# The causal mask of the by-query scores: from a TensorE matmul to the VectorE maximum

### Which function is being tuned?

```python
scores = jnp.einsum('bhqd,bhkd->bhqk', q, k) / jnp.sqrt(hd)
causal = jnp.tril(jnp.ones((S, S), dtype=bool))
scores = jnp.where(causal, scores, -jnp.inf)
attn = jax.nn.softmax(scores, axis=-1)
out = jnp.einsum('bhqk,bhkd->bhqd', attn, v)
```

### What does the change do?

TensorE's mask matmul of the by-query scores is dropped. VectorE handles the diagonal block of each head on its own: one `tensor_tensor_reduce` adds the mask tile to the 128 columns, writes the sum back to PSUM in place, and writes the maximum of the sum. The blocks before the diagonal (none for query tile 0) keep a plain `tensor_reduce`, into a second small tile, which aliases part of `logit`; once per group the two are combined by a maximum. The by-key scores are as they were.

```diff
+        mx_before = logit[:, 0:2, :]
...
-                    nc.vector.tensor_reduce(mx[:, g % 2, :].rearrange("p (j i) -> p j i", j=HG)[:, j0:j0 + n, i], a_view(c), AX.X,
-                                            ALU.max).then_inc(a_max[l], 1)
+                    w = (i + 1) * P
+                    if i > 0:
+                        nc.vector.tensor_reduce(mx_before[:, g % 2, :].rearrange("p (j i) -> p j i", j=HG)[:, j0:j0 + n, i],
+                                                a_view(c)[:, :, 0:w - P], AX.X, ALU.max)
+                    for j in range(n):
+                        at = (j0 + j) * TB + i
+                        last = nc.vector.tensor_tensor_reduce(a_view(c)[:, j, w - P:w], a_view(c)[:, j, w - P:w], causal_b, 1.0, -3e38,
+                                                              ALU.add, ALU.max, mx[:, g % 2, at:at + 1])
+                    last.then_inc(a_max[l], 1)

                 def split_maxima(g):
                     dve.wait_ge(a_max[l], NA * (g + 1))
+                    later = [m[:, g % 2, :].rearrange("p (j i) -> p j i", j=HG)[:, :, 1:TB] for m in (mx, mx_before)]
+                    link(nc.vector.tensor_tensor(later[0], later[0], later[1], ALU.max))
...
-                        nc.tensor.matmul(dst[:, j, :], qr[u][0:SROWS, hl, i * P:(i + 1) * P],
-                                         kr[u][0:SROWS, hl, 0:w], start=True, stop=False)
-
-                        last = nc.tensor.matmul(dst[:, j, w - P:w], ident_b, causal_b, start=False, stop=True)
+                        last = nc.tensor.matmul(dst[:, j, :], qr[u][0:SROWS, hl, i * P:(i + 1) * P],
+                                                kr[u][0:SROWS, hl, 0:w], start=True, stop=True)
```

### What did one profiled run look like?

How to read it: one execution, slowest core, us unless ns; L and a number is a source line. 1 busy time by engine, 2 the same in 40 slices (tenths; PEclk the granted TensorE clock), 3 DMA queues, 4 the chain that set the end, 5 groups by cost and what they waited for, 6 DMA issues and landing times.

```text
span 643.2 us, 9621 instructions
## 1 busy us (share of the span) xinstructions
PE 507.5 (79%) x3124; PEld 333.3 (52%) x3124; DVE 362.3 (56%) x831; ACT 241.7 (38%) x530; POOL 229.3 (36%) x233
## 2 busy tenths in 40 slices
PE   4878879997749992257889798744699999999960
PEld 3454546555437981135446465444456666666640
DVE  3539687544652332484977863489754444444425
ACT  1415556652112331030456465423344444444430
POOL 2213022001042424522301700050457777777650
PEclk9979899989567997595989999965799999999995
DMA  8687152162144432278543903450134454444436
GB/s 291 89 100 98 13 127 41 48 260 105 49 137 143 125 99 82 82 93 111 111 48 50 279 36 136 196 234 33 50 58 77 81 83 74 80 78 79 66 45 199
DMA packets 35136, 67.31 MB, mean 105 GB/s; under 512 B 6900, under 2 KB 27844, under 8 KB 34200
## 3 DMA queue, kind: packets, MB, share of 16 engines
q0 software_dynamic: 14496, 31.08, 27.1%
q1 hardware_dynamic: 20312, 35.64, 18.2%
q10 hardware_dynamic: 288, 0.05, 0.0%
HBM read 38.93 MB, written 14.96 MB: 84 GB/s over the span
## 4 chain that ended last, share of the span: by engine, by line
PE 60%; DVE 17%; DMA 11%; issue 5%; ACT 3%; POOL 3%; SPq 1%; POOLq 0%; DVEq 0%; ACTq 0%
PE bank L1619 15%; PE bank L1640 9%; PE bank L1484 5%; PE bank L1454 4%; DVE mx L1034 4%; DMA big<-mT 4%; PE bank L1434 4%; PE bank L1601 2%; PE bank L1372 2%; PE bank L1628 2%; PE bank L1616 2%; PE bank L1587 2%; PE bank L1404 2%; PE bank L1410 2%; PE bank L1357 2%
## 5 line engine op out<-in xcount | busy, mean ns | idle before, releaser
L1034 DVE TENSOR_REDUCE mx<-bank 128x4 f32<-128x512 f32 (+2 forms) x96 | 97.9, 1040 | 41.2 <-PE bank L1437 40.7
L755 ACT ACTIVATE ptm<-bank 128x512 f32<-128x512 f32 x160 | 92.5, 597 | 61.0 <-PE bank L1457 57.9
L1619 PE MATMUL bank<-big,ptm 128*128 x280 | 110.7, 519 | 0.0
L629 POOL DMA_INDIRECT ptm<-token_rows,token x70 | 69.1, 987 | 91.5 <-DVE token L1239 47.9
L638 POOL DMA_INDIRECT sums<-ptm,token x47 | 74.4, 1583 | 31.3 <-ACT ptm L832 29.6
L1434 PE MATMUL bank<-big 96*128 96x128 bf16 (+3 forms) x256 | 64.3, 317 | 22.3 <-DMA big<-parts 15.5
L431 POOL DMA_DIRECT2D big<-parts x72 | 38.8, 546 | 120.8 <-DVE parts L960 70.7
L1454 PE MATMUL bank<-big 98*128 98x128 bf16 (+3 forms) x256 | 67.5, 308 | 12.2 <-DMA big<-mT 7.5
L1640 PE MATMUL bank<-big,ptm 128*128 (+1 forms) x280 | 72.6, 382 | 0.0
L1619 PEld LDWEIGHTS bank<-big,ptm 128*128 128x128 f32 x280 | 51.9, 200 | 25.7 <-issue 23.2
L1285 DVE TENSOR_SCALAR tok<-bank 128x256 f32<-128x256 f32 x47 | 20.0, 425 | 78.4 <-PE bank L1619 78.4
(11 more groups left out here) (177 smaller groups left out, 819.7 us busy)
## 6 DMA issues: line engine op xcount, KB each, us to landing
big<-parts POOLq DMA_DIRECT2D x72, 128.0 KB, 5.8
big<-in_moe_dram SPq DMA_DIRECT2D x1, 6144.0 KB, 19.2
big<-in_moe_dram POOLq DMA_DIRECT2D x1, 4096.0 KB, 16.2
big<-in_moe_dram SPq DMA_DIRECT2D x1, 3456.0 KB, 11.2
big<-parts SPq DMA_DIRECT2D x24, 128.0 KB, 5.3
results<-ptm SPq DMA_DIRECT2D x23, 128.0 KB, 1.7
sums<-zeros SPq DMA_DIRECT2D x2, 1152.0 KB, 7.5
modbc<-modulation_rows SPq DMA_DIRECT2D x2, 1024.0 KB, 9.8
```

What stands on the lines that cost most here:

```text
L629: nc.gpsimd.indirect_dma_start(out=xt[:, i % 4, :], out_offset=None, in_=xs[l][:, :], in_offset=bass.IndirectOffsetOnAxis(ap=token[:, i:i ...
L755: nc.scalar.activation(dst, src, ACT.Exp).then_inc(b_exp[l], 1)
L1034: nc.vector.tensor_reduce(mx[:, g % 2, :].rearrange("p (j i) -> p j i", j=HG)[:, j0:j0 + n, i], a_view(c), AX.X, ALU.max).then_inc(a_max[l ...
L1619: last = nc.tensor.matmul(dst, xtT[:, off % 2, k, :], moe_w1(l, k, e), start=False, stop=(k == KD - 1))
```

### What were the times without the change?

| | |
|---|---|
| device time, median of 3 | 645.85 us (645.57 to 646.22) |
| span of the profiled execution | 643.2 us |
| TensorE matmul busy | 507.5 us (79%), 3124 instructions |
| VectorE (DVE) busy | 362.3 us (56%), 831 instructions |
| ScalarE (ACT) busy | 241.7 us (38%) |
| GpSimd (POOL) busy | 229.3 us (36%) |
| maxima, L1034, VectorE | x96, 97.9 us busy |
| mask matmuls by query, L1437, TensorE | x256, 52.6 us busy |

### Faster or slower?

Change in run time: +1.6%.

The changed kernel takes 654.36 us (median of 4 runs, 651.97 to 655.9), the kernel before 645.71 us (4 runs, 644.08 to 646.22). The ratio is 1.0159, 95% interval 1.0124 to 1.0195: it is slower by about 1.6%.

What follows compares the result with a forecast made beforehand. The prediction took VectorE to bind the attention loop at 9.8 us per group. With +7 us from about ten steady groups and +9 us from six others, it forecast 661 us, 8 times in 10 between 646 and 687.

Steps and rivals of the forecast that it cites:

- That it would be slower, and through VectorE: Attention loop of both layers: VectorE becomes the engine that binds and the kernel gets slower, chance 0.82.
- TensorE's 0.9 us per group: Attention loop: dropping 16 mask matmuls of 0.06 us each saves TensorE about 0.9 us per group, leaving some 8.8.
- VectorE's sum: Per group: fused instructions add 4.6 us, reductions shrink 6.2 to 4.0, small maximum adds 0.2; net 2.6 more, 9.8 total.
- Steady groups: Attention loop: about ten steady groups at 10.3 to 10.5 us each instead of 9.68, +7 us in all.
- The other groups: Six groups at layers' starts and around the projections' split: most of 2.6 us each, less their waits, +9 us.
- The way to the other side: Attention loop: fused instructions 0.2 us apart, VectorE within its idle 2.5 us, kernel about 639 us; chance of faster 0.13.

### Why the prediction had the right side and overshot

**The main cause.** VectorE had 2.5 us to spare per group of heads and was given 1.7 us more work (7.16 to 8.88 us occupied per steady group). The sum did not exceed its spare time, but the spare time lies in pieces tied to an order: TensorE may write a chunk's scores only when the maximum of the chunk two before it has been read from the same bank. Longer maxima turned into waits of TensorE for them, which in the first layer's attention rose from 3.5 to 13.5 us. In a steady group TensorE did not wait for the maxima at all before, and 0.9 us after the change; its own pace without the mask matmuls is 9.07 us, and 9.07 + 0.9 comes to about the 10.02 us that were measured. In other groups, after longer waits close together (1.94 and 0.86 us), TensorE's clock was also granted at the lower level. That VectorE's load is the cause, the runs show: VectorE's added work with TensorE's mask matmuls kept took 656.25 us (ratio 1.0189); dropping those matmuls with VectorE's work untouched took 638.38 us (0.9896); both together 654.36 us (1.0159). Shortening each fused instruction from 128 to 64 columns, with nothing else in the order changed, brought it to 642.79 us (0.9971). That the two banks are what ties the order together is read from the trace and the program; no run had more banks.

**That it would be slower, and through VectorE:** right. The forecast was 661 us, 646 to 687; measured 654.36.

**TensorE's 0.9 us per group.** That each mask matmul holds TensorE for 0.06 us was right as an upper bound. With only the mask matmuls dropped and VectorE's work left as it was, a group shrank from 9.68 to 9.07 us, by 0.6 and not 0.9, though TensorE waited for nobody; with VectorE loaded, dropping them gave only 0.24 (10.26 to 10.02). The 8.8 us in which TensorE alone was to turn a group were not reached in any run. Where the missing 0.3 us went was not found.

**VectorE's sum was mis-sized.** The forecast took 7.2 us for VectorE's work before, 0.29 us for a fused instruction of 128 columns, 2.6 us more per group and 9.8 us in all, and made VectorE the engine that binds, above the old period "even without an idle moment". Measured: 1.7 us more, 8.9 in all, and 1.14 us still idle in each steady group. VectorE did come to set the pace of these groups, but together with a stretch of 3.1 us of TensorE in each, and not by being full. The step of the sum that failed is that durations were added where distances of starts count. In the timeline of the changed kernel:

```profile
73.05 0.33 DVE L1041 CUSTOM_DVE_ANT_0 bank<-bank,constb 128x128 f32<-128x128 f32 x1
73.30 0.14 DVE L1041 DVE_READ_ACCUMULATOR2_ANT mx<- 128x1 f32 x1
73.30 0.33 DVE L1041 CUSTOM_DVE_ANT_0 bank<-bank,constb 128x128 f32<-128x128 f32 x1
```

The fused instruction has a mean duration of 0.31 us and its readout 0.14, and yet the next one starts after 0.25, at the same moment as the readout. The first instruction of a row is followed after 0.20 to 0.22, so the 16 of a steady group take 3.7 us where 4.6 were reckoned, and that is the whole of the 0.9 us between the forecast 2.6 and the measured 1.7. The price of the readout, named as unknown, was small: the fused form costs 0.05 us more than a plain maximum of the same 128 columns, which start 0.20 us apart. The Trainium skill, page "VectorE: DVE Perf Modes", section "Two Vector instructions with no wait between them", says that an operation which also writes out its accumulator is two instructions, the main one and an accumulator read; the trace agrees, with 256 more instructions than the source has.

**Steady groups.** Forecast were about ten of them at 10.3 to 10.5 us each, +7 us in all; measured 10.02. There are also far fewer of them: of the fourteen steps from one group's last maximum step to the next, seven per layer, only four took 10.02 us in the changed kernel (and 9.62 or 9.68 before). They lost 1.4 us in all. So this term of the sum was too large by a factor of five, in the number of groups above all.

**The other groups.** Forecast were +9 us for six groups, at the starts of the layers and where the projections are split. The steps measured were, in us (the second layer's attention starts at about 295 us in the kernel before, not at 325):

| step | 1 | 2 | 3 | 4 | 5 | 6 | 7 |
|---|---|---|---|---|---|---|---|
| first layer, before | 10.95 | 7.34 | 13.76 | 11.27 | 11.94 | 9.68 | 9.68 |
| first layer, changed | 13.16 | 9.48 | 11.90 | 14.25 | 13.47 | 10.02 | 10.02 |
| second layer, before | 10.95 | 7.34 | 14.08 | 9.62 | 12.69 | 12.69 | 9.68 |
| second layer, changed | 13.14 | 8.10 | 13.44 | 10.02 | 15.18 | 10.89 | 10.02 |

The fourteen steps together took 11.4 us longer, and the ten that are not steady account for 10.0 of it. That this is near the forecast 9 is in part luck, since things that the forecast had not sized pulled in opposite directions. It took off "the waits they had" without a number, and it had no term for the clock or for GpSimd.

- The third step of the first layer became shorter. TensorE had waited there for the DMA of the transposed maxima before, 2.4 of the 4.8 us that went from the list of waits in that layer.
- The clock: the fourth and fifth step of the first layer and the third and fifth of the second each hold a batch of 24 value products at the lower level, 2.48 to 2.79 us instead of 1.50, 4.75 us more in all.
- In the second layer two additions of GpSimd on 128x1024 fp32 (2.3 us each) meet small instructions of VectorE whose operands lie in SBUF, and these lasted up to 2.3 us instead of 0.17:

```profile
363.02 2.20 DVE L1039 TENSOR_SCALAR mneg<-mx 128x16 bf16<-128x16 f32 x1
365.26 2.26 DVE L1040 SCALAR_TENSOR_TENSOR mneg<-mx,mneg 128x16 bf16<-128x16 f32 x1
372.64 1.86 DVE L1048 TENSOR_TENSOR mx<-mx,logit 128x12 f32<-128x12 f32 x1
```

The first two rows are of the kernel before, the third of the changed one. VectorE lost 4.1 us there before and 1.7 after, by where the additions happened to fall, and the sixth step of the second layer became shorter. That the additions held these instructions up is read from the timing; no run moved them.

**Not accounted for:** the difference of the two profiled spans, 10.7 us, is less than these 11.4 us. The first group ended 1.05 us earlier, the stretch between the two attentions was 2.3 us shorter and what follows the second 2.7 us longer. What moved these was not found.

**The way to the other side** asked for fused instructions 0.2 us apart, with 639 us for the kernel. Plain maxima in their place came at that distance and gave 644.86 us, 0.9987 (0.9953 to 1.0021) of the kernel before: no gain that can be measured, though the steady group shrank to 9.42 us. So the forecast of 639 us for that case was too hopeful. What it left out is that waits appear long before VectorE's spare time is used up: with 1.0 us more work per steady group, TensorE's waits for the maxima in the first layer's attention were 7.8 us instead of 3.5.

### What carries over to other kernels?

Before moving work to an engine that "has time left", look at where its idle time lies and who waits for it within the loop: here 2.5 us idle per group could not take 1.7 us of work without loss, because, as the program is written, two alternating banks leave TensorE at most one chunk ahead, and the value products stand between two chunks. Count VectorE's small instructions by the distance of their starts, not by the length of their rows, and count that cutting 6 reductions into blocks costs as such: with equal columns and no mask the cut version (644.86 us) was 0.9% slower than the uncut one (638.38 us). The Trainium skill, page "VectorE: DVE Perf Modes", section "Rules for kernel authors", advises to minimize the number of operations; these two runs agree.

### What did the runs show of the hardware?

- A `tensor_tensor_reduce` on fp32 in PSUM in place with a bf16 tile in SBUF runs as two rows, a main one and an accumulator readout. In a row of them the starts are 0.25 us apart at 128 columns and 0.18 at 64; the readout (0.14 us) and the next main instruction start together.
- Waits for another engine can go with a second cost for TensorE. After 4 us with 1.33 us of work it was granted the lower level for most of the next 4 us, and a batch of 24 fp32 matmuls took 2.69 us instead of 1.50. Four such batches cost 4.75 us in the changed kernel. With the fused instructions shortened or replaced by plain maxima, no batch of 24 took more than 1.50 us, though three and two batches of 8 took 1.7 to 2.0 us instead of 1.08. Putting 256 small matmuls back raised the mean granted clock, 0.870 to 0.876 in four runs, to 0.879 to 0.887 in four, and did not make the kernel faster.
- While GpSimd ran two fp32 additions on 128x1024, small VectorE instructions between SBUF tiles lasted 0.9 to 2.3 us instead of 0.17, one or two of them in each of the six kernels (before, changed and four variants). VectorE's instructions on PSUM at the same time kept their length (0.96 us for 128x768).
